# A decoder layer with routed experts: from every expert on every token to gathered tiles of 128 places

## The chip, the core and the metric

The kernel runs on one NeuronCore of a Trainium2 chip, in one launch. The metric is device time in microseconds (us) of that core; lower is better. Engines are named as the profile names them: PE is TensorE (matmuls), DVE is VectorE, ACT is ScalarE, POOL is GpSimd, SP is the sync engine, which here only issues DMAs.

## The reference

Eight sequences of 256 tokens with 256 features (2048 tokens, 16 row tiles of 128 tokens) pass three sublayers, each followed by a residual add and a layer norm: causal attention with 16 heads, cross attention over 64 context tokens, and a mixture of experts. Only the third is changed:

```
shared = (silu(x @ sw_gate) * (x @ sw_up)) @ sw_down          # width 704
probs  = softmax(x @ router_w.T)                              # 8 experts
top_w, top_i = top_k(probs, 2); top_w = top_w / sum(top_w)
combine = sum(one_hot(top_i, 8) * top_w, axis=1)              # six of eight are zero
h = silu(x @ w_gate[e]) * (x @ w_up[e])                       # width 176, each expert e
routed = sum over e of combine[:, e] * (h @ w_down[e])
x = layernorm(x + routed + sigmoid(x @ shared_gate_w) * shared)
```

## The kernel before

Everything is fp32 data. Products that need it are made of three passes in the float32r form (`three_pass`: high by high, low by high, high by low), with `xh`, `xl` the high and low part of x, transposed. A plain fp32 matmul appears in the trace as two records.

The expert stage treats the eight experts and the shared network as one wide network of 8·176 + 704 = 2112 hidden columns, cut into CH = 17 chunks of 128 (the last has 64). It runs over 4 groups of 512 tokens, 17 chunks each: 68 steps, written out. In a step PE does, for a chunk two steps ahead (`UP = 2`), the gate and up products (12 matmuls of 512 columns, L1318 to L1320), one bf16 matmul (L1629) that spreads the routing weight of each token over the chunk's hidden columns, and for the present chunk the down products (12 matmuls of 256 columns, L1642) into banks 6 and 7. ACT takes silu of the gate (`act_g`, L915) and rounds the product to its high part (`hh_`, L918). DVE multiplies by up (`gu_t`, L1242), by the routing weight (`hf`, L1246), and forms the low part (`hl_`, L1249). After 17 steps DVE adds the group's sum to the residual `y` (L1298); statistics (L1272, L1278) and normalisation (L1290) of a group run beside the next group's steps.

Ahead of the stage the second layer norm is interleaved with the router: logits, then on DVE a chain of small operations that finds the two best experts of each token and their weights (L1167 to L1206), each waiting for the one before. SP issues all loads in a written order: weights of the attention pairs early, the 17 chunks of expert weights during the second norm (ring of 4), results last. POOL makes the low parts of the weights (L682, L685) and has nothing to do after the first group.

Each engine runs its list in order; a wait blocks all that stands behind it on that engine.

## Time and profile before

| | us |
|---|---|
| median of 3 runs (lowest, highest) | 1204.09 (1198.96, 1206.04) |
| the profiled execution, its own time | 1197.04 |
| its span, first to last instruction | 1195.2 |
| of the span: from the first gate product to the last down product | 862.6 to 1186.8 |
| of the span: after it | 8.4 |
| PE busy over the span | 1132.2 (95%) |

The sums of the prediction are made inside the span of the profiled execution. Its own time is 1.84 us longer than that span.

### The profile page before, as it was taken

How to read it: one execution, taken by the hardware profiler on the slowest of the kernel's cores; microseconds unless marked ns; L12 is line 12 of the kernel's file. 1: busy time of each engine (PE TensorE's matmuls, PEld its weight loads, DVE VectorE, ACT ScalarE, POOL GpSimd, SP SyncE). 2: the span in 40 equal slices, each digit the busy share in tenths (PEclk: the TensorE clock that was granted, in tenths of full speed). 3: DMA queues.
4: the chain of work that ended last, by engine and by line, in shares of the span. 5: the costliest groups of instructions: out<-in, count | busy, mean ns of one | idle time of the engine just before them, and what ended most of it. 6: DMA issues, size and time to landing. Idle time of an engine off the chain costs nothing.

```text
span 1195.2 us, 21456 instructions
## 1 busy us (share of the span) xinstructions
PE 1132.2 (95%) x7572; PEld 1004.7 (84%) x7572; DVE 933.5 (78%) x2170; ACT 622.9 (52%) x1573; POOL 321.7 (27%) x257
## 2 busy tenths in 40 slices
PE   5899999999999999999888999998799999999997
PEld 4899999999999999999856888887477777777775
DVE  5999999999999999999887888788566454454554
ACT  4566666656666666666545654464454223232232
POOL 3343333334333243332261332332144000000000
PEclk8999999999999999999988999999899999999999
DMA  9110000000000000000001000000122000000000
GB/s 359 48 28 10 19 19 10 19 10 29 10 17 21 1 28 10 2 1 2 1 23 53 1 2 1 1 1 1 35 80 65 1 1 18 1 1 18 1 10 27
DMA packets 16349, 29.38 MB, mean 25 GB/s; under 512 B 2681, under 2 KB 7801, under 8 KB 15961
## 3 DMA queue, kind: packets, MB, share of 16 engines
q1 hardware_dynamic: 15524, 27.60, 7.0%
q8 instruction: 62, 1.02, 0.4%
q10 hardware_dynamic: 720, 0.42, 0.1%
q14 instruction: 43, 0.35, 0.1%
HBM read 25.91 MB, written 2.10 MB: 23 GB/s over the span
## 4 chain that ended last, share of the span: by engine, by line
PE 75%; DVE 14%; issue 6%; POOL 3%; ACT 1%; DMA 1%; SPq 0%; DVEq 0%; POOLq 0%; ACTq 0%
PE bank L1318 14%; PE bank L1319 14%; PE bank L1320 14%; PE bank L1642 9%; PE bank L1394 4%; PE bank L1346 4%; PE bank L1383 3%; PE bank L1504 3%; DVE rq L1051 2%; POOL qkr L598 2%; PE bank L1395 2%; PE bank L1345 2%; PE bank L1629 2%; DVE xs L1089 2%; PE bank L1481 2%
## 5 line engine op out<-in xcount | busy, mean ns | idle before, releaser
L598 POOL TENSOR_TENSOR qkr<-rcos,rsin 128x512 f32<-128x512 f32 x128 | 165.3, 1292 | 283.2 <-DVE rsin L958 283.2
L724 ACT ACTIVATE qkb<-bank,bqk 128x256 f32<-128x256 f32 x256 | 107.7, 472 | 177.7 <-PE bank L1320 177.7
L1318 PE MATMUL bank<-xh,wqkh 128*128 128x256 f32 x512 | 169.2, 330 | 12.2 <-POOL wqkl L570 12.2
L1320 PE MATMUL bank<-xl,wqkh 128*128 128x256 f32 x512 | 144.9, 283 | 0.0
L1319 PE MATMUL bank<-xh,wqkl 128*128 128x256 f32 x512 | 144.9, 283 | 0.0
L918 ACT ACTIVATE hh_<-hf 128x512 fp32r<-128x512 f32 (+1 forms) x68 | 43.1, 634 | 161.8 <-DVE hf L1246 153.4
L1242 DVE TENSOR_TENSOR gu_t<-bank,act_g 128x512 f32<-128x512 f32 (+1 forms) x68 | 47.0, 691 | 93.4 <-PE bank L1320 75.5
L1318 PEld LDWEIGHTS bank<-xh,wqkh 128*128 128x128 f32 x512 | 98.1, 192 | 15.8 <-issue 9.2
L1318 PE MATMUL bank<-xh,guh 128*128 128x512 f32 x272 | 107.8, 396 | 0.0
L1320 PE MATMUL bank<-xl,guh 128*128 128x512 f32 x272 | 107.1, 394 | 0.0
L1319 PE MATMUL bank<-xh,gul 128*128 128x512 f32 x272 | 106.9, 393 | 0.0
L1319 PEld LDWEIGHTS bank<-xh,wqkl 128*128 128x128 f32 x512 | 98.3, 192 | 3.3
L1320 PEld LDWEIGHTS bank<-xl,wqkh 128*128 128x128 f32 x512 | 97.9, 191 | 0.0
L956 DVE TENSOR_TENSOR rcos<-qkb,cosT 128x512 f32<-128x512 f32 x128 | 88.6, 692 | 9.4 <-ACT qkb L724 3.3
L957 DVE TENSOR_TENSOR rsin<-qkb,sinT 64x512 f32<-64x512 f32 x128 | 87.9, 686 | 1.7
L958 DVE TENSOR_TENSOR rsin<-qkb,sinT 64x512 f32<-64x512 f32 x128 | 87.7, 685 | 1.8
L1249 DVE TENSOR_TENSOR hl_<-hf,hh_ 128x512 fp32r<-128x512 f32 (+1 forms) x68 | 47.1, 692 | 49.0 <-ACT hh_ L918 49.0
L1642 PE MATMUL bank<-dnh,hh_ 128*128 128x256 f32 (+1 forms) x272 | 83.8, 308 | 0.0
L985 DVE CUSTOM_DVE_ANT_0 negs<-bank,maskf 128x128 f32<-128x128 f32 (+1 forms) x256 | 80.4, 352 | 0.1
L1318 PE MATMUL bank<-woh,zh 128*128 128x256 f32 x256 | 77.0, 301 | 0.6 <-DVE zl L975 0.6
L1346 PE MATMUL bank<-qkr 128*128 128x256 f32 x256 | 76.9, 383 | 0.0
L1394 PE MATMUL bank<-probT,V 128*128 128x256 f32 x256 | 76.5, 380 | 0.0
(222 smaller groups left out, 3368.0 us busy)
## 6 DMA issues: line engine op xcount, KB each, us to landing
guraw<-in_wgu SPq DMA_DIRECT2D x17, 256.0 KB, 2.6
qkraw<-in_wqk SPq DMA_DIRECT2D x16, 256.0 KB, 3.2
xraw<-in_xT SPq DMA_DIRECT2D x4, 512.0 KB, 8.1
vraw<-in_wv SPq DMA_DIRECT2D x8, 256.0 KB, 2.7
oraw<-in_wo SPq DMA_DIRECT2D x8, 256.0 KB, 2.9
y<-in_x SPq DMA_DIRECT2D x1, 2048.0 KB, 13.3
wox<-in_wox SPq DMA_DIRECT2D x1, 2048.0 KB, 19.5
dnraw<-in_wdn SPq DMA_DIRECT2D x16, 128.0 KB, 2.7
```

The source lines that it names most:

```text
L598: pool.tensor_tensor(qkr[:, k % 2, :, :], rcos[:, k % 2, :, :], rsin[:, k % 2, :, :], ALU.add).then_inc(rope_done, 1)
L724: ins = act.activation(qkb[:, k % 2, j, :], bQK[k % 2][:, j * T:(j + 1) * T], ACT.Identity, bias=bqk[:, bass.ds(col, 1)])
L956: dve.tensor_tensor(rcos[:, k % 2, :, :], qkb[:, k % 2, :, :], cosT[:, :, :], ALU.mult)
L957: dve.tensor_tensor(rsin[0:64, k % 2, :, :], qkb[64:P, k % 2, :, :], sinT[64:P, :, :], ALU.mult)
L958: dve.tensor_tensor(rsin[64:P, k % 2, :, :], qkb[0:64, k % 2, :, :], sinT[0:64, :, :], ALU.mult).then_inc(ropemul_done, 1)
L985: ins = dve.tensor_tensor_reduce(negs[:, k % 2, lo_:hi_], bS[k % 2][:, lo_:hi_], maskf[:, lo_:hi_], -1.0, -NEG, ALU.add, ALU.min, negmax[: ...
L1318: pe.matmul(dst, lh, rh, start=first, stop=False)
L1319: pe.matmul(dst, ll, rh, start=False, stop=False)
L1320: return pe.matmul(dst, lh, rl, start=False, stop=last)
L1346: pe.matmul(dst[:, P:3 * P], r[:, 0, P:T], r[:, 1, :], start=True, stop=True).then_inc(s_done, 1)
L1394: pe.matmul(dst, V[:, b % V_RING, 0, w], probT[:, k % 2, 0:2 * P], start=True, stop=False)
L1642: ins = pe.matmul(dst, l[0:r, h, rs], w[0:r, k, :], start=k == 0 and n == 0 and i % 2 == 0, stop=k == CH - 1 and n == 2, skip_group_check= ...
```

## The change

The expert stage is split into the shared network, run densely as before, and the routed experts, each run only on its own tokens.

- The dense part has CH = 6 chunks (704 columns; in the last, 64 gate and 64 up columns share one weight tile, so that it needs 6 gate/up matmuls in place of 12). 4 groups make 24 steps. The routing weight is not applied in it any more: L1629 and one DVE multiply per step are gone; the shared gate is applied per token when a group is added to `y`.
- Places: `prefix` counts on PE, by 17 small bf16 matmuls, how many tokens ahead chose each expert. `route_slots`, 19 small DVE operations, turns this into two places per token (`pos`) in a list in which each expert begins at a multiple of 128, and into the expert of each of the 39 tiles (`owner`). 2·2048/128 + 7 = 39 tiles suffice for any routing, and 39 are always run.
- Rows: POOL scatters the 16 row tiles of `y` twice by indirect DMA into `slots_x` in DRAM (32 DMAs of 128 rows of 1 KB). SP loads its 39 tiles and stores 39 result tiles to `slots_o`. POOL gathers them back by 32 indirect DMAs, which DVE multiplies by the token's weight and adds to `y` (`mix`). `slots_x` is set to zero early (5.1 MB in three DMAs on SP's queue, behind the first weights).
- Per tile: PE transposes the rows (2 matmuls of 128 columns), multiplies by the gate and up weights of the tile's expert (2 plain fp32 matmuls of 352 columns), transposes the hidden rows (2), and multiplies by the down weights (2 plain fp32 of 256 columns). The expert's number is read into a PE register once per tile, and the weights are addressed through it. DVE copies the transposed rows and multiplies gate by up; ACT takes silu, copies the transposed hidden rows and the result. Four tiles are in work at a time, one in each step of this chain, each step with one PSUM bank.
- Order: 15 dense steps (`SPLIT`), then all 39 tiles, then the other 9 dense steps. In the first 8 of these DVE does two `mix` each.
- Some semaphore increments that nobody waited for (`passed_...`) are gone in all stages.

```diff
-CH = -(-(E * I + SI) // P)
-LAST = E * I + SI - (CH - 1) * P
+CH = -(-SI // P)
+LAST = SI - (CH - 1) * P
+IH = I // 2
 RING = 4
+TOP_K = 2
+TILES = TOP_K * B * T // P + E - 1
+SPLIT = 15
+X_RING = 4
+O_RING = 4
+G_RING = 4
...
+        slots_x = nc.dram_tensor("slots_x", (TILES * P, D), F32, kind="Internal").ap()
+        slots_o = nc.dram_tensor("slots_o", (TILES * P, D), F32, kind="Internal").ap()
...
+            eng.wait_ge(blank_out, 3 * 16)
...
+        CHUNKS = GROUPS * CH
+
+        def mlp(step, routed):
+
+            for s in range(-UP, SPLIT):
+                step(s)
+            routed()
+            for s in range(SPLIT, CHUNKS):
+                step(s)
...
+            sp.wait_ge(blank_set, 1)
+            for i in range(3):
+                rows_ = slots_x[i * TILES * P // 3:(i + 1) * TILES * P // 3, :].rearrange("(j p) d -> p j d", p=P)
+                sp.dma_start(rows_, blank[:, :].unsqueeze(1).broadcast_to([P, TILES // 3, D])).then_inc(blank_out, 16)
...
+            sp.dma_start(weg[:, :, :, :], t["weg"]).then_inc(expert_in, 16)
+            sp.dma_start(wed[:, :, :, :], t["wed"]).then_inc(expert_in, 16)
+            for g in range(GROUPS):
+                sp.wait_ge(scattered[g], GTT * TOP_K * 16)
+            BEHIND = X_RING + 2
+            for j in range(TILES + BEHIND):
+                if j < TILES:
+                    if j >= X_RING:
+                        sp.wait_ge(xt_mm, j - X_RING + 1)
+                    sp.dma_start(xg[:, j % X_RING, :], slots_x[j * P:(j + 1) * P, :]).then_inc(xg_in[j % X_RING], 16)
+                if j >= BEHIND:
+                    d = j - BEHIND
+                    sp.wait_ge(eo_done, d + 1)
+                    sp.dma_start(slots_o[d * P:(d + 1) * P, :], eo[:, d % O_RING, :]).then_inc(eo_out[d % O_RING], 16)
...
+            pool.memset(blank[:, :], 0.0).then_inc(blank_set, 1)
...
+            pool.wait_ge(blank_out, 3 * 16)
+            pool.wait_ge(xn_done, 2 * NT)
+            pool.wait_ge(pos_done, TOP_K)
+            for n in range(NT):
+                for k in range(TOP_K):
+                    pool.indirect_dma_start(slots_x[:, :], bass.IndirectOffsetOnAxis(ap=pos[k][:, n:n + 1], axis=0),
+                                            y[:, n, :], None).then_inc(scattered[n // GTT], 16)
+            for i in range(O_RING):
+                pool.wait_ge(eo_out[i], 16 * len(range(i, TILES, O_RING)))
+            for n in range(NT):
+                if n >= G_RING:
+                    pool.wait_ge(mix_done, TOP_K * (n - G_RING + 1))
+                for k in range(TOP_K):
+                    pool.indirect_dma_start(back[:, n % G_RING, k, :], None, slots_o[:, :],
+                                            bass.IndirectOffsetOnAxis(ap=pos[k][:, n:n + 1], axis=0))\
+                        .then_inc(back_in[n % G_RING], 16)
...
+            def routed():
+
+                for s in range(-3, TILES):
+                    j = s + 2
+                    if 0 <= j < TILES:
+                        act.wait_ge(eg_mm, j + 1)
+                        if j >= 2:
+                            act.wait_ge(eh_done, j - 1)
+                        act.activation(eg[:, j % 2, :], bank[5][:, 0:I], ACT.Silu).then_inc(eg_done, 1)
+                    j = s + 1
+                    if 0 <= j < TILES:
+                        act.wait_ge(eht_mm, j + 1)
+                        if j >= 2:
+                            act.wait_ge(eo_mm, j - 1)
+                        act.activation(ehT[:, j % 2, :, :], bank[0][0:IH, 0:2 * P], ACT.Copy).then_inc(ehT_done, 1)
+                    j = s
+                    if 0 <= j < TILES:
+                        act.wait_ge(eo_mm, j + 1)
+                        if j >= O_RING:
+                            act.wait_ge(eo_out[j % O_RING], 16 * (j // O_RING))
+                        act.activation(eo[:, j % O_RING, :], bank[2][:, 0:D], ACT.Copy).then_inc(eo_done, 1)
...
+            def route_slots():
...
+                for k in range(TOP_K):
+                    then(dve.tensor_tensor(slot_k[k][:, :, :], slot[:, :, :], rt[1 + k][:, :, :], ALU.mult))
+                    then(dve.tensor_reduce(pos_f[k][:, :], slot_k[k][:, :, :], AX_X, ALU.add))
+                    dve.tensor_copy(pos[k][:, :], pos_f[k][:, :]).then_inc(pos_done, 1)
...
+                dve.tensor_copy(owner[:, :], owner_f[:, :]).then_inc(owner_done, 1)
...
+                    if k >= 2:
+                        dve.wait_ge(hh_done, k - 1)
+                    if k % CH < CH - 1:
+                        dve.wait_ge(u_done, ups(k) + 1)
+                        up = bank[2 + b][0:r, :]
+                    else:
+                        up = bank[b][r:2 * r, :]
+                    dve.tensor_tensor(hf[0:r, b, :], up, act_g[0:r, b, :], ALU.mult).then_inc(hf_done, 1)
+                    dve.wait_ge(hh_done, k + 1)
...
+                if s == 0:
+                    route_slots()
+                if s == 2:
+                    route_weights(0)
+                if s == 3:
+                    route_weights(1)
+                if SPLIT <= s < SPLIT + NT // 2:
+                    mix(2 * (s - SPLIT))
+                    mix(2 * (s - SPLIT) + 1)
+                if s >= 0 and s % CH == CH - 1:
+                    add_group(s // CH)
+                if s == SPLIT + 1:
+                    moments(0)
+                if s == SPLIT + 2:
+                    normalise(0)
...
+            def mix(n):
+
+                dve.wait_ge(back_in[n % G_RING], 16 * TOP_K * (n // G_RING + 1))
+                if n < CHUNKS // CH * GTT - 2 * GTT:
+                    dve.wait_ge(y3_done, n + 1)
+                for k in range(TOP_K):
+                    dve.scalar_tensor_tensor(y[:, n, :], back[:, n % G_RING, k, :], weight[k][:, n:n + 1], y[:, n, :],
+                                             ALU.mult, ALU.add).then_inc(mix_done, 1)
+                    dve.wait_ge(mix_done, TOP_K * n + k + 1)
...
+                dve.wait_ge(scattered[g], GTT * TOP_K * 16)
+                for j in range(GTT):
+                    n = g * GTT + j
+                    dve.scalar_tensor_tensor(y[:, n, :], bank[6 + j // 2][:, j % 2 * D:(j % 2 + 1) * D],
+                                             shared[:, n:n + 1], y[:, n, :], ALU.mult, ALU.add).then_inc(y3_done, 1)
+                dve.wait_ge(y3_done, g * GTT + GTT)
...
+            def prefix():
+
+                pe.wait_ge(picked_done, 2)
+                pe.wait_ge(below_done, 1)
+                pe.wait_ge(ones_set, 1)
+                flat = picked[:, :, :].rearrange("p n e -> p (n e)")
+                pe.matmul(bank[4][:, 0:NT * E], belowb[:, :], flat, start=True, stop=False, skip_group_check=True)
+                for n in range(NT - 1):
+                    later = NT - 1 - n
+                    pe.matmul(bank[4][:, (n + 1) * E:NT * E], onesb[:, :],
+                              picked[:, n:n + 1, :].broadcast_to([P, later, E]), start=False, stop=n == NT - 2,
+                              skip_group_check=True)
+                pe.matmul(bank[4][:, NT * E:2 * NT * E], onesb[:, :], flat, start=False, stop=True,
+                          skip_group_check=True).then_inc(prefix_mm, 1)
...
-                    pe.matmul(bank[4 + b][:, :], sel[:, c * P:(c + 1) * P], combT[:, cols], start=True, stop=True)\
-                        .then_inc(k_done, 1)
...
+                    if s == SPLIT:
+                        pe.wait_ge(ehT_done, TILES)
+                        pe.wait_ge(eo_done, TILES)
...
+            def routed():
+
+                pe.wait_ge(expert_in, 32)
+                pe.wait_ge(owner_done, 1)
+                pe.wait_ge(hf_done, SPLIT + UP)
+                expert = {}
+                for s in range(-3, TILES):
+                    j = s + 3
+                    if j < TILES:
+                        pe.wait_ge(xg_in[j % X_RING], 16 * (j // X_RING + 1))
+                        if j >= 1:
+                            pe.wait_ge(xgT_done, j)
+                        for c in range(KC):
+                            ins = pe.transpose(bank[4][:, c * P:(c + 1) * P], xg[:, j % X_RING, c * P:(c + 1) * P],
+                                               ident[:, :])
+                        ins.then_inc(xt_mm, 1)
+                        expert[j] = pe.value_load(owner[0:1, j:j + 1], min_val=0, max_val=E - 1)
+                    j = s + 2
+                    if 0 <= j < TILES:
+                        pe.wait_ge(xgT_done, j + 1)
+                        if j >= 1:
+                            pe.wait_ge(eh_done, j)
+                        for c in range(KC):
+                            w = weg[:, c, bass.ds(expert[j], 1), :].rearrange("p e i -> p (e i)")
+                            ins = pe.matmul(bank[5][:, 0:2 * I], xgT[:, j % 2, c, :], w, start=c == 0, stop=c == KC - 1)
+                        ins.then_inc(eg_mm, 1)
+                    j = s + 1
+                    if 0 <= j < TILES:
+                        pe.wait_ge(eh_done, j + 1)
+                        if j >= 1:
+                            pe.wait_ge(ehT_done, j)
+                        for c in range(2):
+                            ins = pe.transpose(bank[0][0:IH, c * P:(c + 1) * P], eh[:, j % 2, c * IH:(c + 1) * IH],
+                                               ident[:, :])
+                        ins.then_inc(eht_mm, 1)
+                    j = s
+                    if 0 <= j < TILES:
+                        pe.wait_ge(ehT_done, j + 1)
+                        if j >= 1:
+                            pe.wait_ge(eo_done, j)
+                        for c in range(2):
+                            w = wed[:, c, bass.ds(expert[j], 1), :].rearrange("p e d -> p (e d)")
+                            ins = pe.matmul(bank[2][:, 0:D], ehT[:, j % 2, c, :], w, start=c == 0, stop=c == 1)
+                        ins.then_inc(eo_mm, 1)
```

How PE's list changes, first in the expert stage before, in the middle of a group: the end of one step's gate/up products, the routing-weight matmul, and the beginning of the down products.

```order
L1318 MATMUL bank<-xh,guh 128x512 [waits gut_done]
L1319 MATMUL bank<-xh,gul 128x512
L1320 MATMUL bank<-xl,guh 128x512
L1318 MATMUL bank<-xh,guh 128x512
L1319 MATMUL bank<-xh,gul 128x512
L1320 MATMUL bank<-xl,guh 128x512
L1629 MATMUL bank<-combT,sel 128x512 [waits hf_done]
L1642 MATMUL bank<-dnh,hh_ 128x256 [waits hl_done]
L1642 MATMUL bank<-dnh,hl_ 128x256
L1642 MATMUL bank<-dnl,hh_ 128x256
```

After the change, PE's list between dense steps 14 and 15 holds 39 turns of this kind: rows of tile s+3 transposed (`xg`), its expert's number read (`owner`), gate and up of tile s+2 (`weg`), hidden rows of tile s+1 transposed (`eh`), down of tile s (`wed`).

```order
L1777 MATMUL bank<-ident,xg 128x128 [waits xgT_done,xg_in3]
L1777 MATMUL bank<-ident,xg 128x128
L1780 TENSOR_LOAD owner
L1780 ISA x2
L1788 ISA [waits eh_done,xgT_done]
L1788 MATMUL bank<-weg,xgT 128x352
L1788 ISA
L1788 MATMUL bank<-weg,xgT 128x352
L1796 MATMUL bank<-ident,eh 88x128 [waits ehT_done,eh_done]
L1796 MATMUL bank<-ident,eh 88x128
L1806 ISA [waits eo_done,ehT_done]
L1806 MATMUL bank<-wed,ehT 128x256
```

The 12 matmuls of 512 columns, one of 512 and 12 of 256 of a dense step have no counterpart here; a turn has 8 matmuls, one register load and six register instructions, and waits at four places.

On DVE a step before is three wide operations, with now and then a piece of the last group's norm between them:

```order
L1242 TENSOR_TENSOR gu_t<-bank,act_g 128x512 [waits u_done,silu_done]
L1246 TENSOR_TENSOR hf<-bank,gu_t 128x512 [waits hh_done,k_done,gut_done]
L1249 TENSOR_TENSOR hl_<-hf,hh_ 128x512 [waits hh_done]
L1286 RECIPROCAL ln_rstd<-ln_std 128x4 [waits std_done]
L1290 TENSOR_SCALAR y<-y,ln_mv,ln_rstd 128x256 [waits rstd_done]
```

After the change, the second dense step behind the tiles (step 16) reads on DVE:

```order
L1346 TENSOR_TENSOR hf<-bank,act_g 128x512 [waits hh_done,u_done,silu_done,mix_done]
L1349 TENSOR_TENSOR hl_<-hf,hh_ 128x512 [waits hh_done]
L1381 SCALAR_TENSOR_TENSOR y<-back,weight,y 128x256 [waits y3_done,back_in2]
L1381 SCALAR_TENSOR_TENSOR y<-back,weight,y 128x256 [waits mix_done]
L1381 SCALAR_TENSOR_TENSOR y<-back,weight,y 128x256 [waits y3_done,back_in3,mix_done]
L1381 SCALAR_TENSOR_TENSOR y<-back,weight,y 128x256 [waits mix_done]
L1387 BN_STATS ln_stats<-y 128x6 [waits mix_done]
L1387 BN_STATS ln_stats<-y 128x6 x3
L1390 BN_AGGR ln_mv<-ln_stats 128x2 [waits stat_done]
L1390 BN_AGGR ln_mv<-ln_stats 128x2 x3
```

The two mixes wait for gathered rows (`back_in`), and the next step's `hf` stands behind them.

## Rows read from the trace of the kernel before

**Rows 1.** The page: engines, and the span in 40 equal slices.
```profile
PE 1132.2 (95%) x7572; PEld 1004.7 (84%) x7572; DVE 933.5 (78%) x2170; ACT 622.9 (52%) x1573; POOL 321.7 (27%) x257
...
GB/s 359 48 28 10 19 19 10 19 10 29 10 17 21 1 28 10 2 1 2 1 23 53 1 2 1 1 1 1 35 80 65 1 1 18 1 1 18 1 10 27
```

**Rows 2.** Windows of the expert stage and its end (busy, count, then granted clock).
```profile
862.60:1186.80 324.20, 322.89 (x1718) 252.30 (x1716) 166.15 (x284) 110.40 (x184) 29.78 (x30) 1.00 0.06 19
1186.80:1195.20 8.40, 0.00 (x0) 0.00 (x0) 4.80 (x16) 0.30 (x1) 0.00 (x0) 0.66 0.19 62
```

**Rows 3.** Timeline of PE in one step (start, duration).
```profile
942.67 0.40 PE L1318 MATMUL bank<-xh,guh 128*128 128x512 f32 x1
...
945.22 0.39 PE L1320 MATMUL bank<-xl,guh 128*128 128x512 f32 x1
945.54 0.39 PE L1629 MATMUL bank<-combT,sel 27*128 27x512 bf16 x1
945.86 0.39 PE L1642 MATMUL bank<-dnh,hh_ 128*128 128x256 f32 x1
946.08 0.28 PE L1642 MATMUL bank<-dnh,hl_ 128*128 128x256 f32 x1
...
947.38 0.40 PE L1318 MATMUL bank<-xh,guh 128*128 128x512 f32 x1
```

**Rows 4.** Small bf16 matmuls, timeline of PE ahead of the first steps.
```profile
865.60 0.62 PE L1600 MATMUL bank<-identb,cpart 128*27 128x128 bf16 x8
```

**Rows 5.** Plain fp32 products and transposes: chain in time; timeline of PE.
```profile
696.75 3.46 PE bank L1504 x16
...
709.29 1.09 PE L1495 MATMUL bank<-ident,xs 128*128 128x128 f32 x8 [0.17 <-DVE xs L1089]
710.13 0.36 PE L1318 MATMUL bank<-qch,wqrh 96*128 96x256 f32 x1
```

**Rows 6.** Windows with the granted clock, cross attention and its edges.
```profile
615.00:620.00 5.00, 2.37 (x8) 1.65 (x9) 4.81 (x9) 0.59 (x1) 4.84 (x3) 0.61 0.00 0
715.00:720.00 5.00, 3.86 (x26) 3.33 (x26) 4.58 (x9) 2.61 (x8) 1.28 (x1) 1.00 0.00 0
830.00:835.00 5.00, 4.66 (x16) 3.60 (x15) 4.22 (x11) 2.54 (x4) 0.00 (x0) 0.66 0.00 0
```

**Rows 7.** DMA: SP's issues (timeline), sizes and us to landing.
```profile
30.36 0.33 SPq L540 DMA_DIRECT2D oraw<-in_wo  x1
...
dnraw<-in_wdn SPq DMA_DIRECT2D x10, 128.0 KB, 2.6
```

**Rows 8.** First use of the second pair's weights on ACT, timeline.
```profile
61.10 0.64 ACT L708 ACTIVATE wqkh<-qkraw 128x512 fp32r<-128x512 f32 x1
```

**Rows 9.** Groups of ACT, DVE and POOL (busy, mean ns).
```profile
L682 POOL TENSOR_TENSOR gul<-guraw,guh 128x512 fp32r<-128x512 f32 x12 | 15.5, 1291 | 30.1 <-ACT guh L890 30.1
L915 ACT ACT_TABLE_LOAD x3 | 3.8, 1283 | 0.1
L975 DVE SCALAR_TENSOR_TENSOR zl<-bank,bv,zh 128x256 fp32r<-128x256 f32 x104 | 49.9, 480 | 14.3 <-ACT zh L751 13.4
L1175 DVE TENSOR_REDUCE rcol<-rt 128x8 f32<-128x64 f32 x2 | 0.4, 220 | 0.1
```

**Rows 10.** Timeline of POOL: its part of the sixth chunk of weights.
```profile
880.30 0.74 POOL L685 TENSOR_TENSOR dnl<-dnraw,dnh 128x256 fp32r<-128x256 f32 x1
```

**Rows 11.** Timeline of DVE at the end of the kernel.
```profile
1184.04 0.68 DVE L1249 TENSOR_TENSOR hl_<-hf,hh_ 64x512 fp32r<-64x512 f32 x1 [0.70 <-ACT hh_ L918]
1186.83 1.29 DVE L1298 TENSOR_TENSOR y<-bank,y 128x512 f32<-128x512 f32 x2 [2.11 <-PE bank L1642]
1188.27 1.41 DVE L1272 BATCH_NORM_STATS2 ln_stats<-y 128x6 f32<-128x256 f32 x4
1189.82 0.38 DVE L1278 BATCH_NORM_AGGREGATE mv_tile<-ln_stats 128x2 f32<-128x6 f32 x4
1191.14 1.38 DVE L1290 TENSOR_SCALAR y<-y,ln_mv,ln_rstd 128x256 f32<-128x256 f32 x4
```

399 lines of the change are left out of this document (198 added, 201 removed).

## The prediction

> **What bounds the kernel now.** I read the page first: PE is busy for 95% of the span [rows 1]. Then the window of the expert stage, because only that stage changes in kind: from 862.6 to 1186.8 us, 324.2 us, PE is busy for 322.9 of them at the full clock of 2.4 GHz, DVE for 166, ACT for 110, POOL for 30 [rows 2]. The timeline of one step shows how the 324 us are made [rows 3]: gate and up start at 942.67 and give way at 945.54, which is 2.87 us (start to start 0.232 us for 512 columns); the routing-weight matmul takes 0.32; down takes from 945.86 to 947.38, 1.52 us. That is 4.71 us, and 68 of them are 320. The stage is bound by PE's stream; the rest waits on it. Behind the last product 8.4 us remain for the last group's add, norm and store [rows 2, 11].
>
> **Part 1, the 15 dense steps ahead of the tiles.** PE does 17 chunks of gate/up, 15 whole (2.87) and 2 half (6 matmuls, 6·0.232 + 0.09 = 1.48), and 15 downs (1.52): 43.1 + 3.0 + 22.8 = 68.8 us. The prefix count has 17 small bf16 matmuls at 0.62/8 = 0.08 us [rows 4], with its waits 1.6. Removing L1629 alone is the 0.32 per step. The DVE routing chain costs PE nothing here: the second half of the routing now comes before the first step (13 operations of about 0.25 us with their wait, [rows 9], 3.3 us), while PE does the first two gate/ups (5.7 us); `route_slots` is 19 such operations, 4.8 us, in step 0, where DVE has 2.1 us of other work per 4.39 us and PE is two chunks ahead. Without that cover it would cost up to 4.8. End of part 1: 862.6 + 70.4 = 933.0.
>
> **What must be ready by then.** The scatter starts when POOL has made the low part of the sixth chunk, about 881 as before [rows 10]. For one indirect DMA of 128 rows no row exists. SP's issue of a plain DMA takes 0.33 us; a landing takes 2.6 [rows 7]. These are my bounds, 0.33 if POOL were as quick, 2.6 if each waited for the one before. I take 1.3, POOL's own wide operation [rows 9], since POOL must here form 128 addresses in software. Then 32 scatters end at 922.6, with landing and the first tile load (2·2.6) at 927.8, ahead of 933. The cover ends at 1.46 us per DMA. The 4.3 MB of expert weights are issued near 880 and take 12 us at the 359 GB/s of the first slice [rows 1]. The zeroing, 5.1 MB, takes 14 us at that rate on SP's queue behind DMAs issued until 30.4 [rows 7]; the next weights behind it are first used at 61.1 [rows 8], so it costs nothing, and would cost up to 14 without that gap. The dropped semaphore increments stand on DVE and ACT, beside a busy PE: nothing.
>
> **Part 2, the 39 tiles.** A plain fp32 product of 256 columns takes 3.46/8 = 0.43 us, so one of 352 takes 0.59; a transpose takes (710.13 − 709.29)/8 = 0.105 [rows 5]. PE per tile: 2·0.105 + 2·0.59 + 2·0.105 + 2·0.43 = 2.46 us. The four places where it waits cost about 0.1 each, as between the pieces of a step (0.32 against 0.232, [rows 3]): 2.86. The register load has no row. Its bounds are 0, if it runs while PE still works through queued matmuls, and 2.6, a full trip to memory [rows 7], if PE stands still for it. PE's queued work behind the last wait of a turn is over 2 us, so I take it as mostly hidden and add 0.35: 3.2 us per tile, between 2.86 and 5.5. The loops through one PSUM bank are shorter: product 1.2, silu about 0.35, multiply 0.3, with hand-overs 2.2 us. ACT has about 1.1 us of work per tile and DVE 0.7, SP two issues of 0.35. So 39·3.2 = 125 and 4 us to fill the chain: 933.0 + 129 = 1062.
>
> Here the pages differ from my guess of the load. The Trainium skill, DMA: Bandwidth & Descriptors, section on latency and other measured facts, gives `tensor_load` a floor of about 600 ns. Taken fully exposed, that page would give 3.46 us per tile and 10 us more in all; no row of this trace shows it.
>
> **Part 3, behind the tiles.** PE has 7 gate/ups and 9 downs left, 5·2.87 + 2·1.48 + 9·1.52 = 31 us. It does not set the time. The first two gathered row tiles arrive after ACT's copy (0.4), the store's landing (2.6), two gathers (2.6) and a landing (2.6): 8.2 us, 1070. From there DVE has, in steps 15 to 22: 16 mixes of two operations of 0.48 us [rows 9], 15.4; six times `hf`, `hl_` and the wait of 0.70 for ACT between [rows 11], 12.4; three times statistics, 1.41 + 0.1 + 0.38 = 1.9 [rows 11]; three normalisations, 1.38 + 0.3 = 1.7; the third group's add, 1.8. Sum 40.4. ACT must change its table six times (1.28 each, [rows 9]), of which I leave 2 us exposed. End 1112.4. POOL alone: 0.4 + 2.6 + 32·1.3 + 2.6 + 1 = 48 us, 1110: the two are nearly level, so any dearer gather shows at once. What waits there is DVE in `mix`, with the next `hf` behind it, and PE waits for that. Then the end of before, 8.4, with four narrow adds for two wide ones, 8.9: span 1121.3.
>
> **Sum.** 1195.2 − 1121.3 = 74 us less. The profiled execution's own time becomes 1197.0 − 74 = 1123; the median of the runs is 0.6% above the profiled one (1204.09/1197.04), which gives 1130.
>
> **The rivals.**
> - *The register load stands in the open* (0.20). It is against my guess that nothing but the queue hides it; for it speaks that it stands ahead of every tile's product on PE's own list. With half of a trip to memory (1.3 us) exposed a tile takes 4.2 us, 39 us more: 1169.
> - *The indirect DMAs are dear* (0.17). At 2 us each the scatter is late by 17 us and the gathers bound the tail, 0.4 + 2.6 + 64 + 3.6 = 71 for 50, so 38 us more: 1168. In the tail each 0.1 us costs 3.2 us, ahead of the tiles too from 1.46 on. At about 2.6 us the gain is gone. A page speaks for this: the Trainium skill, SBUF — State Buffer, on who interferes with whom, says that some VectorE copies and scalar operations shut GpSimd out of the port through which it writes DMA descriptors. By that rule gathers stall while DVE normalises, 12 operations in this tail; POOL makes no DMA in the trace before, so no row shows it.
> - *PE falls to half clock in the tiles* (0.09): the case on the other side. After stretches with little PE work the granted clock is down: 0.61 and 0.66, in windows of which one has PE busy for 2.37 of 5 us; with 3.86 of 5, in short gaps, it stays 1.00 [rows 6]. A turn of 3.2 us with 2.46 of streaming is like the latter. If it fell to 1.2 GHz a tile would take 2·2.46 + 0.4 = 5.3 us, 82 us more: 1213. From 5.1 us per tile on the change loses. The Trainium skill, TensorE: Matmul & The Clock Gate, Part 4, says that transposes do not count as PE activity for the clock; by that page 0.42 us of each turn would count as idle.
> - *The work is not saved* (below 0.03): were most tiles still dense, there would be no gain. But the 39 tiles are written out, and 39 tiles of 2.46 us stand against 44 dense steps of 4.71 (207 us) that go.
>
> **How the numbers follow.** My case, 2.7 to 3.7 us per tile and up to 1.45 us per indirect DMA, has 0.52 and spans 1110 to 1150. Lower: no load cost (−13), cheaper DMAs and no table stalls (−5) give 1112; I put 1106 as the lower end. Upper: load or DMAs dear give 1168 each, both together 1207; with 1190 about one in ten is left above. This kernel's runs tell apart 0.5%, which is 6 us: faster means below 1198, slower above 1210. Faster 0.87, same 0.04, slower 0.09 (the half clock, and both dear together).
>
> **What the profile after would show.** PE's period between two `owner` loads (3.2 us; 2.9 or below: hidden, 4 and more: exposed), and the granted clock of those windows. POOL's spacing of scatters and gathers (1.3). DVE in the tail: idle ahead of `mix` for the gathers, or busy throughout. Part 1 ending 70 us after its first gate product, and PE's wait for the first tile. The prediction is wrong if a tile takes over 4 us, if an indirect DMA takes over 1.5, or if the clock falls.

## The result, and the profile after

The changed kernel takes **1100.74 us** (median of 4 runs, 1093.66 to 1105.79) against 1201.53 (4 runs beside it, 1198.59 to 1206.04): a ratio of 0.915, 95% interval 0.908 to 0.923. Six more runs later gave 1101.06 and 0.9185 (0.9156 to 0.9213). I had forecast 1130, between 1106 and 1190. The sign and the place were right, the gain was larger than my range allowed.

The profiled execution took 1105.79 us, with a span of 1104.0. Its page, engines and the slices of PE and its clock, answers to [rows 1]:

```profile
span 1104.0 us, 20410 instructions
PE 1026.7 (93%) x6893; PEld 923.8 (84%) x6893; DVE 872.8 (79%) x2136; ACT 591.8 (54%) x1576; POOL 364.2 (33%) x301
PE   5899999999999999999998799999998799999974
PEclk8999999999999999999999659999999899999977
```

PE is busy for eight tenths or more of every slice but the first and the last two. The windows cut the expert stage in its three parts: the dense steps ahead of the tiles, the tiles, and what follows. The columns are those of [rows 2] (busy and count for PE, weight load, DVE, ACT, POOL; granted clock; DMA share; GB/s).

```profile
874.90:942.50 67.60, 67.60 (x392) 58.14 (x391) 37.60 (x84) 25.28 (x47) 40.23 (x40) 1.00 0.25 80
942.50:1045.80 103.30, 99.05 (x469) 71.73 (x466) 30.27 (x79) 38.40 (x118) 0.00 (x0) 0.99 0.30 94
1045.80:1104.00 58.20, 37.17 (x180) 32.05 (x180) 40.97 (x106) 16.15 (x25) 32.35 (x32) 0.73 0.37 111
```

That is 229.1 us from the first dense product of the stage to the end, where the kernel before had 332.6 (862.6 to 1195.2, [rows 2]): 103.5 us less. I had forecast 70.4 + 129 + 59.3 = 258.7. So 2.8 us of the error lie in the first part, 25.7 in the tiles and 1.1 in the tail.

PE in two turns of the tiles, timeline (start, duration, line, operation):

```profile
1001.58 0.38 PE L1777 MATMUL bank<-ident,xg 128*128 128x128 f32 x2
1001.80 1.35 PE L1788 MATMUL bank<-weg,xgT 128*128 x4
1002.99 0.38 PE L1796 MATMUL bank<-ident,eh 128*88 128x128 f32 x2
1003.21 1.03 PE L1806 MATMUL bank<-wed,ehT 88*128 x4
1004.07 0.38 PE L1777 MATMUL bank<-ident,xg 128*128 128x128 f32 x2
1004.29 1.35 PE L1788 MATMUL bank<-weg,xgT 128*128 x4
```

The gate product starts at 1001.80 and again at 1004.29, 2.49 us later, and no row carries an idle time. Between the four groups there is no gap, and where the register load stands in PE's list (between L1777 and L1788) nothing shows. In the trace that load starts at 1000.19, 1.6 us ahead of the gate product at 1001.80 that needs it, while PE still works through matmuls of the turn before. (The two plain fp32 products of 352 columns are four records here; the two transposes are two.)

POOL, timeline: the first scatters, and the first gathers of the tail, with the one that took longest.

```profile
892.15 1.20 POOL L749 DMA_INDIRECT slots_x<-y,pos  x1 [3.14 <-DVE pos L1302]
...
894.93 0.96 POOL L749 DMA_INDIRECT slots_x<-y,pos  x1 [0.30 <-issue]
...
1048.40 0.99 POOL L757 DMA_INDIRECT back<-slots_o,pos  x1 [114.59 <-DMA slots_o<-eo]
1049.69 0.96 POOL L757 DMA_INDIRECT back<-slots_o,pos  x1 [0.30 <-issue]
1050.96 1.45 POOL L757 DMA_INDIRECT back<-slots_o,pos  x1 [0.30 <-issue]
```

Two scatters on, at 894.93, 2.78 us have gone; over all 32, the last issued at 932.85, it is 1.31 from start to start. A gather takes mostly 1.25, 1.32 in the mean, and 0.30 of each step is no work of POOL. I had taken 1.3.

DVE in the tail, timeline, against [rows 11]:

```profile
1052.49 1.00 DVE L1381 SCALAR_TENSOR_TENSOR y<-back,weight,y 128x256 f32<-128x256 f32 x2 [0.90 <-DMA back<-slots_o,pos]
1055.61 1.00 DVE L1381 SCALAR_TENSOR_TENSOR y<-back,weight,y 128x256 f32<-128x256 f32 x2 [2.12 <-DMA back<-slots_o,pos]
1056.64 0.69 DVE L1346 TENSOR_TENSOR hf<-bank,act_g 128x512 f32<-128x512 f32 x1
1058.04 0.69 DVE L1349 TENSOR_TENSOR hl_<-hf,hh_ 128x512 fp32r<-128x512 f32 x1 [0.70 <-ACT hh_ L981]
...
1093.73 2.04 DVE L1381 SCALAR_TENSOR_TENSOR y<-back,weight,y 128x256 f32<-128x256 f32 x4
1095.80 1.66 DVE L1407 SCALAR_TENSOR_TENSOR y<-bank,shared,y 128x256 f32<-128x256 f32 x4
```

DVE waits for gathered rows only at first (0.90, 2.12, and 1.00 at 1060.65). From there to 1101.3 it works throughout, but for 0.7 us in each `hf`/`hl_` pair while ACT makes `hh_`, and once 0.36 for ACT's `ln_std`. ACT's five table loads in the tail show nowhere as a longer wait.

### The profile page after: what moved, and what is told of

The parts are those of the page before. It is cut to its first block, busy times and chain, and to the rows that moved or that the text cites. A ratio compares the mean times of both kernels' runs of the same rounds, so it can differ in the third digit from the quotient of the medians.

```text
span 1104.0 us, 20410 instructions
## 1 busy us (share of the span) xinstructions
PE 1026.7 (93%) x6893; PEld 923.8 (84%) x6893; DVE 872.8 (79%) x2136; ACT 591.8 (54%) x1576; POOL 364.2 (33%) x301
## 4 chain that ended last, share of the span: by engine, by line
PE 71%; DVE 18%; issue 5%; POOL 2%; ACT 2%; DMA 1%; SPq 0%; DVEq 0%; POOLq 0%; ACTq 0%
PE bank L1440 12%; PE bank L1442 11%; PE bank L1441 11%; PE bank L1516 4%; PE bank L1468 4%; PE bank L1788 4%; PE bank L1505 3%; PE bank L1806 3%; PE bank L1626 3%; DVE rq L1134 3%; PE bank L1517 2%; PE bank L1467 2%; DVE xs L1172 2%; PE bank L1603 2%; PE bank L1760 2%
## 5 line engine op out<-in xcount | busy, mean ns | idle before, releaser
L1059 DVE SCALAR_TENSOR_TENSOR zl<-bank,bv,zh 128x256 fp32r<-128x256 f32 x128 | 61.2, 479 | 24.0 <-ACT zh L821 22.8
L757 POOL DMA_INDIRECT back<-slots_o,pos x32 | 32.4, 1011 | 124.2 <-DMA slots_o<-eo 114.6
L1440 PE MATMUL bank<-wvh,xh 128*128 128x256 f32 x256 | 71.9, 281 | 0.7 <-DVE y L1049 0.7
L1442 PE MATMUL bank<-wol,zh 128*128 128x256 f32 x256 | 72.2, 282 | 0.0
L1441 PE MATMUL bank<-woh,zl 128*128 128x256 f32 x256 | 72.1, 282 | 0.0
L1442 PE MATMUL bank<-wvl,xh 128*128 128x256 f32 x256 | 71.5, 279 | 0.0
L1441 PE MATMUL bank<-wvh,xl 128*128 128x256 f32 x256 | 71.4, 279 | 0.0
```

What stands on the lines that cost most here:

```text
L1059: dve.scalar_tensor_tensor(zl[:, hh, b % Z_RING, :], bZ[k % 2][:, 0:T], bv[:, bass.ds((pair + ahead) * 2 + hh, 1)], zh[:, hh, b % Z_RING, ...
L1440: pe.matmul(dst, lh, rh, start=first, stop=False)
L1441: pe.matmul(dst, ll, rh, start=False, stop=False)
L1442: return pe.matmul(dst, lh, rl, start=False, stop=last)
```

## Experiments

Where a stretch is given "from the first dense product", it runs from the first `guh` product of PE, so that what happens ahead of the expert stage drops out. There are sixteen runs: thirteen edited kernels, and three kernels run a second time.

### The register load: left out, four times, in the open

`no_load` takes the load away, `load_x4` makes it four times, `load_exposed` first lets PE run dry, and `drain_only` does that without a load. Where the load is left out a tile takes a constant expert, so its products use other weights than they should.

```
-  expert[j] = pe.value_load(owner[0:1, j:j + 1], ...)
+  expert[j] = j * E // TILES                       # no_load
+  for _ in range(4): expert[j] = pe.value_load(...)  # load_x4
+  pe.wait_ge(xt_mm, j + 1); the load as it was     # load_exposed
+  pe.wait_ge(xt_mm, j + 1); the constant           # drain_only
```

> The load of the expert number from `owner` is left out in all 39 tiles; the tile takes the constant expert j*8//39 instead, so the routed products use other weights than the reference's in some tiles. The changed kernel has 2.49 us per tile where I had forecast 3.2. Theory (the load runs while PE still works through queued matmuls): the tile stays at 2.49 us and the stage from the first gate product of the tiles to the last `eo` copy stays at 101 us. Rival (the load is a small part of the period): the tile comes down to the 2.46 us of the stream or below, 1 us or more over the stage. In both the scatters, gathers and the tail are as in the changed kernel.

> The same register load is done four times in a row per tile, the last is used; nothing else changes. Theory (hidden by the queue of matmuls ahead of it, at most some 2 us deep): if one load takes 0.3 us of PE's sequencer or less, four take under 1.2 us and the period stays at 2.49. If one takes 0.6 us, four take 2.4 us, which is about all the cover, and the period grows to between 2.6 and 3.5. Rival (each load goes out to memory and comes back, 1.3 to 2.6 us, and only the first was covered): 4 to 8 us more per tile, 150 to 300 us in all.

> Ahead of each register load PE waits for the end of its own transposes, so that no matmul is queued when the load goes out: it stands in the open, as the rival of the prediction had it. Theory: the period rises from 2.49 by the drain (0.1 to 0.2) and by the whole load. With 0.3 to 0.6 us for a load that is 2.9 to 3.3 us, 16 to 32 us over 39 tiles. Rival (the load takes a trip to memory, 1.3 us or more): 3.9 us or more, 55 us or more. If the load is nearly free, under 0.1 us, the period is that of the run with the drain alone.

> Control to the run with the load in the open: PE waits for the end of its transposes at the same place, and the load is left out (constant expert j*8//39, so other weights than the reference's in some tiles). The difference of the two periods is the price of a load with nothing queued. Theory: 2.6 to 2.7 us per tile, 4 to 8 us over the stage. Rival (waits on PE's own matmuls cost as the forecast had it, 0.1 each): 2.59 us.

PE in the tiles with four loads, with the load in the open, and with the drain alone (timelines, one fence each):

```profile
1003.13 1.45 PE L1789 MATMUL bank<-weg,xgT 128*128 x4 [0.82 <-DVE xgT L1419]
...
1006.72 1.45 PE L1789 MATMUL bank<-weg,xgT 128*128 x4 [0.83 <-DVE xgT L1419]
```

```profile
1000.83 1.45 PE L1789 MATMUL bank<-weg,xgT 128*128 x4 [0.90 <-DVE xgT L1419]
...
1004.49 1.45 PE L1789 MATMUL bank<-weg,xgT 128*128 x4 [0.90 <-DVE xgT L1419]
```

```profile
1001.61 1.45 PE L1789 MATMUL bank<-weg,xgT 128*128 128x352 f32 x4
...
1004.42 1.45 PE L1789 MATMUL bank<-weg,xgT 128*128 128x352 f32 x4
```

Over the 31 turns in the middle of the stage the period is 2.49 us without the load (as with it), 3.61 with four, 3.65 with one in the open, 2.81 with the drain alone. So one load costs 3.65 - 2.81 = 0.83 us (before rounding) where nothing is queued (2.49 + 0.32 for the drain + 0.83), and nothing where the queued matmuls last longer. The profile puts the pauses of 0.82 and 0.90 down to DVE's `xgT`; since the run with the drain alone has none there, they are the load's. Four loads go out 0.65 us apart, and from the first of them to the gate product 2.8 us pass, of which 0.9 in the mean show as PE's pause: some 2 us of loads had been hidden. The first theory holds. The one of a trip of 1.3 us or more falls, and so does the one that a load is a small part of the period. The sizes lie above what I had written down: 3.61 us against at most 3.5, 3.65 against at most 3.3, 2.81 against at most 2.7.

The kernels' times are 1097.03 us without the load, and 1142.94, 1140.02 and 1106.80. Without the load the whole stage is 1.9 us shorter (227.2 for 229.1), although the middle turns are not: 0.9 are gained by the fourth turn, where little is queued yet, 0.7 in the last turn and behind it, and 0.4 in the tail; what makes the last two is not shown.

The rival of a clock at half speed can be read here too. In the run with the load in the open PE is busy for 60 of 80 us in the tiles, at 1.00 (window, columns as above):

```profile
980.00:1060.00 80.00, 60.26 (x265) 41.10 (x264) 16.85 (x44) 21.67 (x66) 0.00 (x0) 1.00 0.24 73
```

### Half of the gate/up product: what sets 2.49 us

```
-  for c in range(KC): ... start=c == 0, stop=c == KC - 1
+  for c in range(1):  ... start=True, stop=True
```

> In the tiles PE leaves out the second half of the gate/up product (one matmul of 352 columns for two), so the routed products are wrong by half of their sum. The stream per tile falls from 2.46 by 0.59 to 1.87 us. Theory (PE's stream alone sets the period; the loop through one PSUM bank is about 2.2 us minus the 0.6 of the product left out): 1.9 us per tile, 23 us less over 39 tiles. Rival 1 (the forecast's 0.1 us at each of four waits): 2.3 us. Rival 2 (the register load of 0.83 us, with less queued work to hide it): 2.1 to 2.5 us. The granted clock should stay at 1.00.

PE, timeline:

```profile
980.58 0.85 PE L1788 MATMUL bank<-weg,xgT 128*128 x2
981.27 0.38 PE L1796 MATMUL bank<-ident,eh 128*88 128x128 f32 x2
981.49 1.03 PE L1806 MATMUL bank<-wed,ehT 88*128 x4
982.36 0.38 PE L1777 MATMUL bank<-ident,xg 128*128 128x128 f32 x2
982.58 0.76 PE L1788 MATMUL bank<-weg,xgT 128*128 x2
...
984.48 0.50 PE L1788 MATMUL bank<-weg,xgT 128*128 x1
```

The products start at 980.58, 982.58 and 984.48: 1.90 us for the second turn, and from the first gate product to the last down 78.3 us for 100.8, which is 0.58 per tile less, the price of the product left out. The sum of the pieces is 0.22 + 0.59 + 0.22 + 0.86 = 1.89 us, so the period is PE's stream and nothing else, even at 1.9 us; neither the four waits nor the load comes to light.

### Scatters twice, and three dense steps fewer ahead of the tiles

`scatter_x2` scatters each row tile a second time into a buffer `slots_y` of its own, and waits for both. `split12_fill` sets `SPLIT = 12`, with the mixes of `fill_tail` (below).

> Each of the 32 indirect scatters is done twice, the second time into an unused buffer in DRAM; the first tile waits for all 64. Theory (1.27 us per indirect DMA on POOL, cover of about 5 us at the end of part 1): POOL's scatters last 40.6 us longer, to about 974 in the changed kernel's timeline; PE stands for 34 to 38 us ahead of the first tile, and the kernel is that much slower, 1132 to 1138. Rival (they overlap, or the spacing is set by the data and not by the issue): another spacing than 1.27. Second point, the half clock: behind PE's pause the granted clock falls for the first tiles; they then take up to 5 us each for as long as it lasts.

> SPLIT is 12 for 15: three dense steps (13.2 us of PE) move from ahead of the tiles to behind them, and the mixes stand between `hf` and `hl_` as in the other kernel of this call. PE has some 27 us of idle time behind the tiles. Theory (the 32 scatters, at 1.27 us each and done only near 936 us, are the cover that ends): PE reaches the tiles at 929 and waits for the scatter until about 940, so that of 13 us only 4 are gained there; the tail has three `hf`/`hl_` pairs more on DVE (1.4 us each with the gap filled), 4 us. In all within 3 us of the run with the mixes moved alone. Rival (the scatter doesn't hold it back, or the tail has room): 8 us or more faster. Second rival: the tail is longer by more than 6 us and the kernel slower.

The run with the doubled scatters, its windows ahead of and in the tiles, and what PE and DVE waited for (timelines):

```profile
950.00:975.00 25.00, 1.47 (x5) 0.73 (x5) 0.66 (x2) 0.00 (x0) 14.59 (x16) 0.54 0.32 110
975.00:1000.00 25.00, 24.30 (x99) 16.73 (x100) 6.57 (x18) 7.63 (x24) 0.00 (x0) 0.85 0.25 75
1000.00:1040.00 40.00, 40.00 (x194) 29.61 (x193) 12.33 (x33) 15.85 (x49) 0.00 (x0) 1.00 0.35 106
```

```profile
909.73 1.66 DVE L1410 SCALAR_TENSOR_TENSOR y<-bank,shared,y 128x256 f32<-128x256 f32 x4 [7.98 <-DMA slots_x<-y,pos]
```

```profile
972.80 0.66 PE L1780 MATMUL bank<-ident,xg 128*128 128x128 f32 x2 [24.22 <-DMA xg<-slots_x]
```

The spacing does not grow (1.28 us in the mean of 64). The kernel takes 1136.19 us, and the stretch from the first dense product 266.0 for 229.1: 36.9 us more, inside the 34 to 38 of the expectation. But only 24.2 of them stand where I had put them. Another 10.4 arise in the dense steps, where `add_group(0)` must not overwrite rows of `y` that are still being scattered and DVE stands for 7.98 us, PE for 7.45; the granted clock is 0.53 from 907 to 918 us, which fits the other 3 us. After the pause the clock is 0.54, then 0.85, and 1.00 from 1000 on; the tiles as a whole take 103.2 us for 100.8, so it costs 2.4 us there and not the 2.8 per tile of my rival.

With SPLIT at 12 PE waits ahead of the tiles as expected, and once more behind them (timeline):

```profile
935.57 0.66 PE L1780 MATMUL bank<-ident,xg 128*128 128x128 f32 x2 [7.77 <-DMA xg<-slots_x]
...
1078.22 0.55 PE L1763 MATMUL bank<-dnh,hh_ 128*128 128x256 f32 x1 [4.89 <-DVE y L1410]
```

The first tile comes 4.9 us sooner than in the changed kernel (4 were expected), so the cover was 4.9 us for 32 scatters: 1.31 + 0.15 = 1.46 us per DMA is where it ends, as forecast. The tail, from the last `eo` copy to the end, grows from 54.6 us (the run with the mixes moved alone) to 65.0, by 10.4 where I expected 4. PE can't begin the fourth group's downs, which go to the same banks, before DVE has added the third group, and that add is queued behind the mixes of step 17. From there on DVE waits for PE's products (0.61, 0.97 and 1.78 us), where in the changed kernel it waits for none. My main theory ("within 3 us") was wrong: from the first dense product to the end it is 231.9 us, 6.1 more than with the mixes alone and 2.8 more than the changed kernel. The median, 1104.98 us (ratio 0.9188, 0.9136 to 0.9239), says the same less sharply; its interval overlaps theirs. The second rival was right. With `SPLIT = 14`:

> SPLIT is 14 for 15, with mixes between `hf` and `hl_`. The first tile's product comes 4.4 us sooner, since the last scatter still ends ahead of it (58.9 us behind the first dense product, PE at 63.1 and the tile about 65.3). Theory: three steps moved made the tail 10.4 us longer, so one makes it 3.5; in all 1 us less than the run with the mixes moved alone, which ended 225.8 us behind its first dense product. Rival (the tail is bound by POOL's gathers for one step more): 3 to 4 us less. Second rival: the tail grows by over 5 us and it is slower.

It took 1092.83 us (6 runs, ratio 0.9119, 0.9086 to 0.9151), and 225.9 us from the first dense product, where the run with the mixes alone had 225.8: 4.7 us gained up to the last `eo` copy, 4.8 lost behind it, where the theory had 3.5: nothing is left over.

### The tail: idle slots filled, half of the gathers

`fill_tail` (run again as `fill_again`) does one of the two mixes of a step between `hf` and `hl_`; `gather_half` gathers the rows of the first choice only.

```
     dve.tensor_tensor(hf[0:r, b, :], up, act_g[0:r, b, :], ALU.mult)
+    if SPLIT <= s < SPLIT + NT // 2: mix(2 * (s - SPLIT))
     dve.wait_ge(hh_done, k + 1)
     dve.tensor_tensor(hl_[0:r, h, :], ...)

-    for k in range(TOP_K):      # gather_half
+    for k in range(1):
```

> In steps 15 to 22 DVE does the first of the two row tiles' mixes between `hf` and `hl_`, where it stood idle for 0.7 us until ACT had made `hh_`; the work is the same. In the tail of the changed kernel DVE is busy from 1056.6 to 1101.3 us but for seven such gaps (4.9 us), and POOL's last gather is issued at 1089.4, with the last mix ending at 1095.8. Theory (DVE sets the tail, POOL is some 2.5 us behind it): the six gaps with a mix to put into them go, 4.2 us, of which 2.5 to 4 show at the end. Rival (POOL's gathers set it, 32 at 1.25 us): nothing, DVE waits for gathered rows in the same measure. Ratio to the kernel before 0.912 against the 0.915 of the changed kernel, if the theory holds.

> The changed kernel with the mixes between `hf` and `hl_` once more, as the measure beside the three others. Theory: 225.8 us from the first dense expert product to the end, as in its first profile, against 229.2; median 1097, 3 to 4 us below the changed kernel.

> POOL gathers only the rows of the first choice of each token, 16 indirect DMAs for 32, and both mix operations read them, so the second choice's output is left out of the result. DVE's work is unchanged. Theory (DVE sets the tail): only its early waits for gathered rows go, about 3 us of 0.9, 2.1 and 1.0 in the timeline, and the kernel ends 3 to 5 us earlier; the spacing of the gathers stays at 1.25. Rival (POOL sets the tail): 10 us or more.

DVE with the slots filled, timeline of one step:

```profile
1065.35 0.66 DVE L1346 TENSOR_TENSOR hf<-bank,act_g 128x512 f32<-128x512 f32 x1
1065.92 0.99 DVE L1384 SCALAR_TENSOR_TENSOR y<-back,weight,y 128x256 f32<-128x256 f32 x2
1066.95 0.69 DVE L1351 TENSOR_TENSOR hl_<-hf,hh_ 128x512 fp32r<-128x512 f32 x1
...
1081.87 1.01 DVE L1384 SCALAR_TENSOR_TENSOR y<-back,weight,y 128x256 f32<-128x256 f32 x2 [0.73 <-DMA back<-slots_o,pos]
```

The gaps are gone, and DVE waits 0.73 us for the last rows instead: POOL's gathers are now level with it, as the theory had it (2.5 us behind). The stretch from the first dense product is 225.8 and 225.9 us, 3.3 less than 229.1 and 229.2. Half of the gathers give 225.9, 3.2 less: DVE bound that tail, and POOL was close behind. (The spacing says little there, since POOL waits for the mixes; without such a wait two gathers still start 1.26 to 1.77 us apart.) The medians, 1096.85 and 1097.05 (fill) and 1093.31 (half the gathers), are less sharp than these stretches.

### Ahead of the expert stage: the spread of the executions

The profiled execution of the changed kernel begins its first dense product at 874.9 us, the kernel before at 862.6. Both were run again.

> The kernel before, unchanged, in more executions, to see how far its own times lie apart and where. So far seven of its runs lie between 1196.8 and 1206.8 us, and the lower the mean granted clock (0.980, 0.976, 0.970) the longer the span (1194.4, 1198.7, 1202.6). Theory (the cross-attention part between 600 and 860 us loses the clock for one stretch more or fewer, whatever the kernel): its times spread over 8 to 12 us, the profile has its first expert product at 862 to 875 us, and the stage behind that takes 332.6 us in every profile. Rival (the change itself made that part longer): the kernel before stays within 3 us at 862.

> The changed kernel, unchanged, in more executions. Theory: the same spread of 8 to 12 us as the kernel before; whatever the time, the stretch from the first dense expert product to the end is 229.1 us within 0.5, against 332.6 before. Ratio between 0.912 and 0.917. Rival (the changed kernel has its own source of spread): that stretch moves by over 2 us between profiles.

The kernel before spread from 1196.18 to 1205.83 us (12 runs); spans 1194.4 to 1197.8 go with a mean granted clock of 0.979 and 0.980, spans of 1200.2 and more with 0.965 to 0.976. The changed kernel: 1095.2 to 1096.7 with 0.963 to 0.965, 1101.8 to 1102.8 with 0.951 to 0.953. So in each kernel a lower clock goes with executions that are up to some 8 us longer. Where it is lost shows in the window from 620 to 660 us, of the kernel before, and of the changed one in its first and its second profile:

```profile
620.00:660.00 40.00, 35.04 (x168) 24.82 (x167) 31.75 (x53) 23.81 (x45) 11.60 (x7) 0.84 0.14 40
```

```profile
620.00:660.00 40.00, 34.52 (x98) 21.23 (x98) 29.88 (x49) 20.81 (x38) 9.43 (x6) 0.50 0.13 39
```

```profile
620.00:660.00 40.00, 33.29 (x134) 23.20 (x135) 31.01 (x51) 19.62 (x37) 9.64 (x6) 0.71 0.12 40
```

PE is busy for 33 to 35 us in all three, but gets through 168 matmuls at 0.84, 134 at 0.71 and 98 at 0.50. The change touches no matmul of that part, only increments and waits of semaphores. From the first `qch` product, near 623 to 629 us, to the first dense one it takes 238.8 to 239.1 us in all eleven profiles with 0.71 or more in that window, 241.8 in the one with 0.67, and 243.9 to 246.5 in the six with 0.64 or less, so the slow stretch goes with 5 to 7 us more.

The stage is sharp: 229.1 and 229.2 us in the changed kernel, 332.6 twice in the kernel before. The first theory holds for the spread, but not wholly: both profiles of the kernel before reach the stage at 862.6 and 861.8, and of the sixteen of the changed kernel and its variants one (862.2) does; the others come at 864.7 or later. About 3 us of that lie between 601 and 628 us: from the last `woh` product to the first `qch` one it takes 21.8 and 21.7 us in the kernel before, and 26.0 and 25.1 in the changed one. It is not the change alone, though: of its variants `no_load` (21.7), `scatter_x2` (22.7) and `yield_one` (21.6) are quick there too. The ratio of the second series, 0.9185, lies just outside the 0.912 to 0.917 that I had written down. DVE and POOL there, in the second profile of the changed kernel (timelines):

```profile
609.48 7.37 DVE L445 TENSOR_SCALAR y<-y,ln_mv,ln_rstd 128x256 f32<-128x256 f32 x4
...
619.17 2.97 DVE L445 TENSOR_SCALAR y<-y,ln_mv,ln_rstd 128x256 f32<-128x256 f32 x2
```

```profile
616.79 2.77 POOL L699 TENSOR_SCALAR pen<-pen 128x1024 f32<-128x1024 f32 x1
619.65 2.34 POOL L701 TENSOR_TENSOR pen<-pen 128x1024 f32<-128x1024 f32 x1
```

A normalisation of one row tile takes 0.35 to 0.40 us elsewhere; here one that starts at 619.63 ends at 622.1, just behind POOL's addition (619.65 + 2.34 = 621.99). The profile has DVE's start 0.02 us ahead of POOL's, so it does not tell which had the other wait from the first. In the kernel before, the same two take 0.72 together, because POOL's addition comes 1.0 us behind them. Three kernels make POOL wait for normalised row tiles (two of them with the mixes moved as well):

```
+  pool.wait_ge(xn_done, 6)   ahead of pen + pen2              # all three
+  pool.wait_ge(xn_done, 4)   ahead of keys - seg              # yield_two_fill
+  pool.wait_ge(xn_done, 4)   ahead of wqr - wqrh, instead     # yield_three_fill
```

> One wait is added to the changed kernel, far ahead of the experts: GpSimd starts its two-input addition on `pen` (2.34 us) only when VectorE has normalised six row tiles. Theory (VectorE's normalisation can't run beside GpSimd's two-input operation and stands until it ends): the sixth normalisation takes 0.40 us for 2.50, and the step from the last product of the first phase to the first product with `qch` takes 22 us, as in the kernel before, for 25; some 3 us less in all. Rival (that 3 us comes from the clock or a late transfer): it stays at 25 us.

> As the run before, with a second such wait (GpSimd's subtraction that makes `pen`, 1.9 us, waits for four normalised row tiles) and with the mixes between `hf` and `hl_` in the tail. Theory: the first four normalisations, 7.4 us now, come down to about 3 (the first still stands behind the subtraction for `wqrl`); the first `qch` product comes 3 to 7 us sooner than in the changed kernel, and the whole kernel is 6 to 9 us faster than it. Rival: GpSimd, now 1.5 us later, keeps VectorE standing at the next group instead, and nothing more is gained than by one wait.

> As yield_two_fill, but the first wait for four normalised row tiles stands already ahead of GpSimd's subtraction for `wqrl` (2.37 us). Theory: all four normalisations then take 0.4 us each, 1.6 in all for 7.4; GpSimd starts `wqrl` 2.7 us later. Gain over yield_two_fill 0 to 2 us. Rival: `wqrl` and what hangs on it (the transfers of the rotation tables behind it) become late and it is slower than yield_two_fill.

DVE in the last of them, timeline:

```profile
610.06 1.38 DVE L445 TENSOR_SCALAR y<-y,ln_mv,ln_rstd 128x256 f32<-128x256 f32 x4
...
613.75 3.50 DVE L445 TENSOR_SCALAR y<-y,ln_mv,ln_rstd 128x256 f32<-128x256 f32 x2
```

With POOL held back the four normalisations take 1.38 us for 7.37, so that POOL makes them long is shown. The next two now stand behind POOL (3.50 for 2.97), but most of the gain stays: from the last `woh` product to the first `qch` one it takes 19.4 us (`yield_two_fill`) and 20.6 (`yield_three_fill`), against 25.5 in `fill_again`, the same kernel without the waits. That is 5 to 6 us, within the 3 to 7 of the theory.

It is lost again behind that: both reach the first dense product at 868.0 and 867.5 us, where `fill_again` has 868.0, since the way there takes 245.2 and 243.9 us for 239.1, with the clock between 620 and 660 at 0.64 and 0.57 for 0.73. Whether the earlier start brings the longer slow stretch about or it came by chance in two single profiles is open.

`yield_one` took 1095.68 us, but in its profile POOL's addition came late by itself and the wait did not act, so it settles nothing; it ran up to 1103.31 like the others. `yield_two_fill` took 1093.38 us (5 runs, only 1093.17 to 1095.88; ratio 0.9115, 0.9091 to 0.9138) and `yield_three_fill` 1095.88 (0.9131, 0.9105 to 0.9157), so that no gain of the third wait shows, beside 1097.05 (0.9146, 0.9115 to 0.9177) without the waits. `yield_two_fill` and `split14_fill` have the lowest medians of the versions that keep the result, about 0.7% below the changed kernel (0.9185 in the longer comparison). That either is better than the mixes moved alone is not shown: the intervals overlap, and the stage takes 225.8 to 225.9 us in all of them.

## Why the prediction was wrong in size

The step that failed is the term of a tile in part 2: 2.46 us of stream, 0.4 for four waits and 0.35 for the load, 3.2 in all. It measured 2.49, the stream alone. Over 39 tiles the waits are 15.6 us and the load 13.7; 1.2 us more of stream and 2.2 more for filling and emptying the chain bring this to about the 25.7 missed. What bounds the tiles, and where the gain comes from, was forecast rightly.

- **The waits, 0.4 us.** I took 0.1 for each hand-over from a step of the kernel before, where it shows at the change to the routing-weight matmul. In the tiles it does not exist, since each wait is met before PE has worked through what is queued: 2.49 with the full product, and 1.90 with 0.59 taken out. The same gap was counted twice per dense step in part 1: a step is 2.79 + 1.42 = 4.21 us and not 4.39, which over 15 steps is 2.7 of the 2.8 us by which part 1 was too long.
- **The register load, 0.35 us.** "Mostly hidden" was right, the 0.35 added for doubt was not. The load costs 0.83 us with nothing queued and nothing in the tiles. The Trainium skill, DMA: Bandwidth & Descriptors, section Latency and other measured facts, gives `tensor_load` a floor of about 600 ns; the 0.83 us measured in the open lies above that floor, but taking it as exposed would have added to a term that was already too large.
- **The stream, 2.46 us, the scatters and the gathers** (1.31 and 1.32 in the mean for 1.3; end of cover at 1.46 as said) were right. The tail (58.2 for 59.3) was right in what bounds it, DVE with POOL nearly level, but its closeness is in part luck: the first mix came 6.7 us behind the last `eo` copy and not 8.2, and the end took 8.2 for 8.9; the 2 us for table loads did not show, while DVE waited 3.1 us for the second and third pair of gathered rows, which I had not counted. And DVE's wait of 0.7 in each pair, counted as fixed, can be filled.
- **The rivals.** Load in the open: it is not (`no_load`). Dear indirect DMAs: no, though a gather takes up to 1.45 when it falls behind certain operations of DVE (last section). Half clock: refuted by 0.99 over the tiles and 1.00 in their middle, with transposes in 0.44 of each 2.49 us, and by 1.00 even with PE busy for three quarters. My low end, 1106, assumed the load at nothing but kept the 0.4 for waits, and that is why the range missed.
- **What cost nothing** (zeroing, blank rows' DMA, dropped increments): the last product of `woh` with `zh` in the first phase starts at 600.7 to 603.4 us in the changed kernel and its variants and at 601.0 and 601.7 before. Nothing can be told from it.
- **The total.** 103.5 us were gained in the stage, 100.8 in the medians; the 2 to 3 us between lie ahead of it, in a part whose matmuls the change does not touch. The clock and DVE behind POOL are what differs there. What makes the 25 us of the one stretch out of 22 is not shown: POOL's wait for `wqr` is 1.9 us in both profiles before and 2.2 and 2.3 in the two after, but it is 1.9 in three variants that take 25 us, and 2.2 in `no_load`, which takes 21.7.

## What to carry to other kernels

When an engine is to be kept full by its own queue, take its stream alone as the likeliest period, and give waits and loads a price only where the queue is empty: at the filling of a chain and behind a drain. Make the low end of the range the sum without any allowance. And for a transfer or a load that hides, work out how much cover it has (here some 2 us for 0.83, and 4.9 us for all the scatters), since that says at what size it begins to cost.
